# A transformer block on eight cores: bf16 copies of the FFN and output weights, LayerNorm sums on VectorE, and the residual added by DMA

## Chip, cores and metric

One Trainium2 chip, all 8 cores, one program on each. Every core works on one sequence of the batch of 8 (2048 tokens of 4096 channels), with the same weights, and talks to no other core. The metric is the device time in microseconds of the slowest core.

## The reference

A block of two residual parts, each a LayerNorm, a sub-layer and a second LayerNorm on the sub-layer's output:

```python
x = x + _layernorm(_L0_attn_ref(_layernorm(x), Wqkv, bqkv, Wo, bo))
x = x + _layernorm(_L0_ffn_ref(_layernorm(x), up, down, perm))
...
# attention: one head of width 1024
qkv = x @ Wqkv + bqkv;  q, k, v = split(qkv)
out = softmax(q @ k.T / 32) @ v @ Wo + bo
...
# FFN: 16 heads of 256 channels of the permuted input
t = x[:, perm].reshape(rows, 16, 256)
t = gelu(einsum('bhd,hdm->bhm', t, up))        # up: 16 x 256 x 1024
t = einsum('bhm,hmd->bhd', t, down)            # down: 16 x 1024 x 256
out = t.reshape(rows, 4096)[:, unperm]
```

Inputs and output are float32. The host has already permuted the channels of x, the weights and the bias.

## The kernel before

The kernel has no scheduler: it is written in three blocks, and in each block every engine has its own list of instructions, written out by hand, with semaphores between them. An engine works its list strictly in order, and a `wait_ge` in it holds everything behind it, DMA issues on the queues of SP (SyncE) and POOL (GpSimd) too. Between two blocks stands a barrier that all five engines must reach. A core handles 16 tiles of 128 rows (T = 16).

DMAs that change the type (float32 in DRAM to bf16 in SBUF) are issued by POOL. Plain copies and the transposing DMA are issued by SP.

**Block 1, LayerNorm 1 and Q, K, V (lines 169 to 326).** Per tile t, POOL loads `xb` (three buffers, L184). DVE (VectorE) sums it (`s1q`, L261) while ACT (ScalarE) squares it and sums that (`s2q`, L227; the squares themselves go into `h1` and are not used). DVE works out the variance from both (L263 to L273), ACT takes Ln and Exp for 1/sigma (L231, L233), DVE makes the bias (L277), ACT writes the normalized tile `h1` (L237). PE (TensorE) transposes it in four batches of eight (L305), and DVE copies each batch to `h1T` (L286). DVE's list takes up tile t+1 only behind the four copies of tile t. Then PE multiplies `h1T` with 24 weight slices `wbuf` (L321), which POOL loads two slices ahead (L194, of 1 MB as bf16). ACT adds the bias, and SP stores Q, K and V in DRAM scratch (L213).

**Block 2, attention (lines 364 to 648).** SP loads `kT` (L368), loads V by 16 transposing DMAs into `v_sb` (L373), and then the first query tile `qt` (L381). POOL loads the output weights `wo_sb` (eight casting DMAs of 1 MB each, L387), the bias `bo_sb` (L389) and the residual tiles `xr` (L395). PE starts when `kT` and the first `qt` are there. A loop over 16 query tiles follows: scores, softmax, transposes, times V, times Wo (L454), LayerNorm 2 and residual, and the store of the result `x1` as bf16 in DRAM scratch (L403, L408).

**Block 3, FFN (lines 679 to 930).** Four chunks of four row tiles (`FTS` = 4). Per chunk:
- SP loads the four `x1` tiles (`x1c`, L688, 4 MB). ACT normalizes each (L722), PE transposes (L836), DVE copies to `h2T` (L770).
- For each of 16 groups `gi`, PE does the up product (L854, 16 matmuls of 512 columns), ACT the GELU (L732), PE the down product (L871, 32 matmuls of 256 columns), DVE copies to `f_raw` and sums (L781). POOL loads `up_sb` and `dn_sb` of each group (L709, L711, four buffers, casting, 0.5 MB each as bf16); its list runs over all chunks, so it loads the first groups of the next chunk while the current chunk ends.
- The end of the chunk: ACT squares and sums four tiles (L740), Ln and Exp (L745, L748), then writes each normalized tile to one of two float32 buffers `outb` (L757); DVE adds `x1c` to it (L819, semaphore `sadd`); SP stores it (`out`, L695). A buffer of `outb` is written again only when its store has landed. SP's list has the next chunk's `x1c` load behind the four stores.

Of the kernel before, what the change touches and what calls it, by code (L numbers as in the profile page):

```python
# [9 lines left out]
BF16 = mybir.dt.bfloat16  # L10
# [27 lines left out]
def build_program(S=2048):  # L38
# [29 lines left out]
    x1_hh = nc.dram_tensor("x1_scr", [T, 128, C], BF16, kind="Internal").ap()  # L68

    with ExitStack() as gctx:  # L70
# [39 lines left out]
        s_q3 = Sem(gctx, nc, "a_sq3")  # L110
        s_v3 = Sem(gctx, nc, "a_sv3")
# [36 lines left out]
        with ExitStack() as ctx:  # L148
# [4 lines left out]
            wbuf = [E(nc.sbuf_tensor(f"wbuf{i}", [128, CT, 128], BF16)) for i in range(2)]  # L153
            qev = [E(nc.sbuf_tensor(f"qev{i}", [128, 512], BF16)) for i in range(4)]
# [14 lines left out]
            with nc.Block() as blk:  # L169
                @blk.gpsimd  # L170
                def _(g):
                    g.dma_start(out=identG[:], in_=id_h[:]).then_inc(s_id.h, 16)
                    s_id.n += 16
                    for name, dst, src in (("bq", bq_s, bq_h), ("bk", bk_s, bk_h),
                                           ("bv", bv_s, bv_h)):
                        d = g.dma_start(out=dst[:], in_=src[:])
                        sbl.inc(d, 16)
                    for ch in range(NQ):
                        for i in range(QTS):
                            t = ch * QTS + i  # L180
                            if t >= 3:
                                g.wait_ge(sh1.h, t - 2)
                                g.wait_ge(sx[t % 3].h, 16 * (t // 3))
                            d = g.dma_start(out=xb[t % 3][:],  # L184
                                            in_=x_h[t * 128:(t + 1) * 128, :])
                            sx[t % 3].inc(d, 16)
                        for f in range(24):
                            fg = ch * 24 + f
                            if fg >= 2:
                                g.wait_ge(smm.h, SC * (fg - 1))  # L190
                                g.wait_ge(swl[fg % 2].h, 16 * (fg // 2))
                            src = wq_h[f] if f < 8 else (
                                wk_h[f - 8] if f < 16 else wv_h[f - 16])
                            d = g.dma_start(out=wbuf[fg % 2][:], in_=src)  # L194
                            swl[fg % 2].inc(d, 16)

# [22 lines left out]
                def _(s):  # L219
                    s.wait_ge(sbl.h, 48)  # L220
                    for ch in range(NQ):
                        for i in range(QTS):
                            t = ch * QTS + i
                            if t >= 2:
                                s.wait_ge(stp.h, 4 * (t - 1))
                            s.wait_ge(sx[t % 3].h, 16 * (t // 3 + 1))
                            a = s.activation(h1[t % 2][:], xb[t % 3][:], AF.Square,  # L227
                                             accum_out=s2q[:, t:t + 1])
                            ssq.inc(a)
# [6 lines left out]
                            s.wait_ge(snm.h, t + 1)  # L236
                            a = s.activation(h1[t % 2][:], xb[t % 3][:], AF.Identity,  # L237
# [20 lines left out]
                def _(v):  # L258
                    for t in range(T):
                        v.wait_ge(sx[t % 3].h, 16 * (t // 3 + 1))  # L260
                        a = v.reduce_sum(s1q[:, t:t + 1], xb[t % 3][:], axis=AX.X)  # L261
# [4 lines left out]
                        v.wait_ge(ssq.h, t + 1)  # L266
# [61 lines left out]
        with ExitStack() as ctx:  # L328
# [35 lines left out]
            with nc.Block() as blk:  # L364
                @blk.sync
                def _(sy):
                    for dt in range(8):
                        d = sy.dma_start(out=kT[:, dt, :], in_=k_hh[dt])  # L368
                        skt.inc(d, 16)
                    for kt_i in range(T):  # L370
# [14 lines left out]
                def _(g):  # L385
                    for dt in range(8):
                        d = g.dma_start(out=wo_sb[:, dt, :], in_=wo_h[dt])  # L387
                        swo.inc(d, 16)
# [25 lines left out]
                def _(tn):  # L414
                    for t in range(T + 1):
# [28 lines left out]
                        if t >= 1:  # L444
                            tn.wait_ge(s_ote.h, t)
                            if t == 1:
                                tn.wait_ge(swo.h, swo.n)
                            for cq in range(8):
# [201 lines left out]
        with ExitStack() as ctx:  # L650
# [28 lines left out]
            with nc.Block() as blk:  # L679
                @blk.sync  # L680
                def _(sy):
                    for c in range(NF):
                        if c >= 1:
                            sy.wait_ge(sadd.h, FTS * c)
# [4 lines left out]
                        sxl.inc(d, 16)  # L689
                        for tl in range(FTS):  # L690
                            tg = c * FTS + tl
                            sy.wait_ge(sadd.h, tg + 1)
# [9 lines left out]
                def _(g):  # L702
                    for c in range(NF):
                        for gi in range(G):
                            gg = c * G + gi
                            if gg >= 4:
                                g.wait_ge(sdnt.h, FTS * (gg - 3))
                                g.wait_ge(swf[gg % 4].h, 32 * (gg // 4))
                            d = g.dma_start(out=up_sb[gi % 4][:], in_=up_h[gi])  # L709
                            swf[gg % 4].inc(d, 16)  # L710
                            d = g.dma_start(out=dn_sb[gi % 4][:], in_=dn_h[gi])  # L711
                            swf[gg % 4].inc(d, 16)
# [50 lines left out]
                def _(v):  # L763
                    for c in range(NF):
# [51 lines left out]
                        for tl in range(FTS):  # L816
                            tg = c * FTS + tl
                            v.wait_ge(snm4.h, tg + 1)
                            a = v.tensor_add(outb[tl % 2][:], outb[tl % 2][:],  # L819
                                             x1c[:, tl, :])  # L820
                            sadd.inc(a)
# [111 lines left out]
```

## Time and profile before

| | |
|---|---|
| median of 2 runs | 2662.51 us (2642.41 and 2682.62) |
| the profiled execution | 2642.06 us |
| its slowest core (core 6), first to last instruction | 2640.5 us |
| spans of the 8 cores | 2631.7 to 2640.5 us |
| granted TensorE clock of core 6, mean of the span | 0.845 |
| PE / ACT / DVE busy | 65% / 33% / 25% |
| moved by DMA per core | 229 MB, 87 GB/s |

A profiled line has the kernel's line number (L261), the engine, the operation and the tiles (written tile before the arrow, read tiles behind it). PEld is PE's loading of weights. SPq and POOLq are the DMA issues of SP and POOL. DMA bytes are those that are written, so a casting DMA of 1 MB reads 2 MB. A DMA's time is from its issue to its landing.

### The profile page before, as it was taken

The numbers are of one execution on the slowest core, as the hardware profiler recorded it, in microseconds if no ns is written. First come the engines' busy times: TensorE is split into PE (matmuls) and PEld (weight loads), VectorE is DVE, ScalarE is ACT, GpSimd is POOL, SyncE is SP. The second block draws the span as 40 slices with busy tenths as digits, with TensorE's granted clock in tenths as the row PEclk, the third lists the DMA queues.
The fourth block names the chain that finished last, engine by engine and source line by source line (L and its number), as shares of the span: only waits on it lengthen the run. The fifth ranks groups of instructions, "written<-read, shape, count | busy, mean of one in ns | idle before, by whom it ended". The sixth has DMA issues, their size and how long they took to land. (4 is left out here: it accounts for less than half of the span.)

```text
span 2640.5 us, 25354 instructions; the slowest of 8 cores (2631.7 to 2640.5 us)
## 1 busy us (share of the span) xinstructions
PE 1718.5 (65%) x9433; PEld 905.4 (34%) x9600; DVE 647.9 (25%) x1396; ACT 873.6 (33%) x706; POOL 113.3 (4%) x217
## 2 busy tenths in 40 slices
PE   1224999999999802776767676734942961880791
PEld 1212444444444301332323232312631641550561
DVE  4453000000000000334343444432232223223223
ACT  4544101101010000233232424234564554544655
POOL 0000000000000000000000000000100110110010
PEclk7556999999999955998889898877976995995996
DMA  6443233232332296113131312106964775586373
GB/s 96 67 77 50 52 57 61 50 68 51 57 63 50 54 190 104 40 37 72 37 72 36 72 37 56 44 34 142 140 124 167 128 128 191 96 137 214 65 128 127
DMA packets 83271, 229.24 MB, mean 87 GB/s; under 512 B 38976, under 2 KB 51264, under 8 KB 68688
## 3 DMA queue, kind: packets, MB, share of 16 engines
q0 software_dynamic: 30224, 152.10, 33.2%
q1 hardware_dynamic: 52928, 75.51, 9.0%
q8 instruction: 80, 1.31, 0.2%
q14 instruction: 39, 0.32, 0.0%
HBM read 295.74 MB, written 62.91 MB: 136 GB/s over the span
## 5 line engine op out<-in xcount | busy, mean ns | idle before, releaser
L321 PE MATMUL ps_q<-h1T,wbuf 128*128 128x512 bf16 x3010 | 659.8, 379 | 3.4 <-issue 0.2
L321 PEld LDWEIGHTS ps_q<-h1T,wbuf 128*128 128x128 bf16 x3072 | 300.7, 98 | 362.4 <-issue 0.3
L454 PE MATMUL ps_p<-wo_sb,oT 128*128 128x512 bf16 x1002 | 250.3, 412 | 174.9 <-DVE oT L502 173.3
L732 ACT ACTIVATE midT<-ps_m 128x1024 bf16<-128x1024 f32 x256 | 248.4, 1021 | 219.0 <-PE ps_m L854 218.7
L854 PE MATMUL ps_m<-h2T,up_sb 128*128 128x512 bf16 x968 | 238.8, 378 | 44.1 <-ACT midT L732 36.2
L871 PE MATMUL ps_f<-dn_sb,midT 128*128 128x256 bf16 x2048 | 233.4, 273 | 0.0
L506 DVE TENSOR_REDUCE negmax<-ps_s 128x1 f32<-128x2048 f32 x16 | 36.5, 2282 | 795.1 <-PE ps_s L438 795.1
L836 PE MATMUL ps_t<-identG,h 128*128 128x128 bf16 x512 | 43.7, 245 | 285.3 <-ACT h L722 274.1
L454 PEld LDWEIGHTS ps_p<-wo_sb,oT 128*128 128x128 bf16 x1024 | 106.0, 105 | 318.7 <-issue 217.9
L871 PEld LDWEIGHTS ps_f<-dn_sb,midT 128*128 128x128 bf16 x2048 | 200.3, 98 | 36.1
L781 DVE TENSOR_SCALAR_CACHE_REDUCE f_raw<-ps_f 128x256 bf16<-128x256 f32 x256 | 98.6, 422 | 399.5 <-PE ps_f L871 399.3
L438 PE MATMUL ps_s<-kT,qt 128*128 128x512 bf16 x501 | 115.3, 386 | 117.1 <-DMA qt<-q_scr 116.5
L305 PE MATMUL ps_t<-identG,h 128*128 128x128 bf16 x512 | 58.2, 303 | 192.6 <-ACT h L237 191.2
L854 PEld LDWEIGHTS ps_m<-h2T,up_sb 128*128 128x128 bf16 x1024 | 90.1, 97 | 171.8 <-issue 95.5
L836 PEld LDWEIGHTS ps_t<-identG,h 128*128 128x128 bf16 x512 | 35.8, 110 | 293.8 <-issue 292.1
L520 DVE SCALAR_TENSOR_TENSOR pb<-ps_p,rs_t,bo_sb 128x512 bf16<-128x512 f32 x128 | 96.1, 751 | 135.7 <-PE ps_p L454 135.7
L613 ACT ACTIVATE o_sb<-ps_s 128x1024 bf16<-128x1024 f32 x16 | 16.4, 1024 | 320.6 <-PE ps_s L488 320.6
L305 PEld LDWEIGHTS ps_t<-identG,h 128*128 128x128 bf16 x512 | 49.8, 138 | 200.8 <-issue 199.5
L438 PEld LDWEIGHTS ps_s<-kT,qt 128*128 128x128 bf16 x512 | 50.0, 99 | 175.7 <-issue 120.5
L488 PE MATMUL ps_s<-v_sb,attnT 128*128 128x512 bf16 x256 | 98.1, 383 | 0.8
L484 PE MATMUL ps_s<-v_sb,attnT 128*128 128x512 bf16 x240 | 92.2, 384 | 0.0
L253 ACT ACTIVATE qev<-ps_q,bq_s 128x512 bf16<-128x512 f32 x32 | 22.0, 687 | 204.2 <-PE ps_q L321 204.2
(88 smaller groups left out, 1274.1 us busy)
## 6 DMA issues: line engine op xcount, KB each, us to landing
up_sb<-upw POOLq DMA_DIRECT2D x64, 512.0 KB, 5.5
dn_sb<-dnw POOLq DMA_DIRECT2D x64, 512.0 KB, 8.1
out<-outb SPq DMA_DIRECT2D x16, 2048.0 KB, 7.1
xb<-x POOLq DMA_DIRECT2D x16, 1024.0 KB, 10.4
xr<-x POOLq DMA_DIRECT2D x16, 1024.0 KB, 11.1
x_scr<-x1b POOLq DMA_DIRECT2D x16, 1024.0 KB, 4.7
x1c<-x_scr SPq DMA_DIRECT2D x4, 4096.0 KB, 20.9
wbuf<-wq POOLq DMA_DIRECT2D x8, 1024.0 KB, 11.4
```

The lines of the kernel that those rows point to most:

```text
L305: last = tn.transpose(ps_t[bg % 2][:, j, :], h1[t % 2][:, ct * 128:(ct + 1) * 128], identG[:])
L321: last = tn.matmul(ps_q[grp % 4][:], wbuf[fg % 2][:, ct, :], h1T[:, ct, s_i * 512:(s_i + 1) * 512], start=(ct == 0), stop=(ct == CT - 1))
L438: last = tn.matmul(ps_s[:, s_i * 512:(s_i + 1) * 512], qt[t % 2][:, dt, :], kT[:, dt, s_i * 512:(s_i + 1) * 512], start=(dt == 0), stop=(d ...
L454: last = tn.matmul(ps_p[pg % 3][:], oT[(t - 1) % 2][:, dt, :], wo_sb[:, dt, cq * 512:(cq + 1) * 512], start=(dt == 0), stop=(dt == 7))
L484: tn.matmul(ps_o[:, 0:512], src, v_sb[:, kt_i, 0:512], start=(kt_i == 0), stop=(kt_i == T - 1), skip_group_check=True)
L488: last1 = tn.matmul(ps_o[:, 512:1024], src, v_sb[:, kt_i, 512:1024], start=(kt_i == 0), stop=(kt_i == T - 1), skip_group_check=True)
L520: a = v.scalar_tensor_tensor(out=pb2[(t - 1) % 2][:, cq * 512:(cq + 1) * 512], in0=ps_p[pg % 3][:], scalar=rs_t[:, t - 1:t], in1=bo_sb[:, ...
L732: a = s.activation(midT[gi % 2][:, 2 * q:2 * q + 2, :], ps_m[q % 2][:], AF.Gelu)
L781: a = v.tensor_scalar(out=f_raw[:, tt, gi * 256:(gi + 1) * 256], in0=ps_f[bank][:, (tt % 2) * 256:(tt % 2) * 256 + 256], scalar1=1.0, scal ...
L836: last = tn.transpose(ps_t3[bg % 2][:, j, :], h2[tg % 2][:, ct * 128:(ct + 1) * 128], identG[:])
L854: last = tn.matmul(ps_m[q % 2][:, mi, :], up_sb[gi % 4][:, kt_i, mt, :], h2T[:, 2 * gi + kt_i, :], start=(kt_i == 0), stop=(kt_i == 1))
L871: last = tn.matmul(ps_f[bank][:, (tt % 2) * 256:(tt % 2) * 256 + 256], midT[gp % 2][:, mt, tt * 128:(tt + 1) * 128], dn_sb[gp % 4][:, mt, ...
```

## The change

It has four parts.

1. In block 1, DVE sums `xb` by a `tensor_scalar` (times 1.0) with an accumulator in place of `reduce_sum`, and the squares by a `scalar_tensor_tensor` (xb times xb) with an accumulator; both write to a new bf16 scratch tile `vscr`. ACT's Square is gone, and with it the wait of DVE on it. ACT's wait on the transposes (`stp`) stands before its Identity now.
2. At the end of block 1, POOL issues 40 DMAs from DRAM to DRAM that cast `wo`, `up` and `dn` to bf16 copies in DRAM scratch, and waits for all of them (`s_wc`). They are 8 x 1 MB and 32 x 0.5 MB as written.
3. In block 2, `wo_sb` is loaded from the bf16 copy by SP, between `kT` and the transposing DMAs. In block 3, `up_sb` and `dn_sb` are loaded from the bf16 copies by SP, behind the chunk's `x1c` and ahead of its stores.
4. In block 3, DVE's add of the residual is gone. POOL issues two accumulating DMAs per tile instead (2048 columns each), which read `x1` from DRAM (bf16) and add it into `outb` (float32) in SBUF; SP's store waits for both (`s_acc`). The wait ahead of the next `x1c` load is now on the normalized tiles `h2` of the chunk before.

```diff
@@ block 1, gpsimd, behind the wbuf loads
+                    for dt in range(8):
+                        d = g.dma_start(out=wo_bf[dt], in_=wo_h[dt])
+                        s_wc.inc(d, 16)
+                    for gi in range(G):
+                        d = g.dma_start(out=up_bf[gi], in_=up_h[gi])
+                        s_wc.inc(d, 16)
+                        d = g.dma_start(out=dn_bf[gi], in_=dn_h[gi])
+                        s_wc.inc(d, 16)
+                    g.wait_ge(s_wc.h, s_wc.n)
@@ block 1, scalar
-                            if t >= 2:
-                                s.wait_ge(stp.h, 4 * (t - 1))
-                            s.wait_ge(sx[t % 3].h, 16 * (t // 3 + 1))
-                            a = s.activation(h1[t % 2][:], xb[t % 3][:], AF.Square,
-                                             accum_out=s2q[:, t:t + 1])
-                            ssq.inc(a)
@@ block 1, vector
-                        a = v.reduce_sum(s1q[:, t:t + 1], xb[t % 3][:], axis=AX.X)
+                        a = v.tensor_scalar(out=vscr[:], in0=xb[t % 3][:],
+                                            scalar1=1.0, scalar2=None,
+                                            op0=ALU.mult, op1=ALU.add,
+                                            accum_out=s1q[:, t:t + 1])
+                        qch_v.rt(v, a)
+                        a = v.scalar_tensor_tensor(out=vscr[:], in0=xb[t % 3][:],
+                                                   scalar=1.0, in1=xb[t % 3][:],
+                                                   op0=ALU.mult, op1=ALU.mult,
+                                                   accum_out=s2q[:, t:t + 1])
                         qch_v.rt(v, a)
...
-                        v.wait_ge(ssq.h, t + 1)
@@ block 2, sync, between the loads of kT and v_sb
+                    for dt in range(8):
+                        d = sy.dma_start(out=wo_sb[:, dt, :], in_=wo_bf[dt])
+                        s_wol.inc(d, 16)
@@ block 2, gpsimd
-                    for dt in range(8):
-                        d = g.dma_start(out=wo_sb[:, dt, :], in_=wo_h[dt])
-                        swo.inc(d, 16)
@@ block 3, sync
-                            sy.wait_ge(sadd.h, FTS * c)
+                            sy.wait_ge(sh2.h, FTS * c)
                             sy.wait_ge(sxl.h, 16 * c)
...
                         d = sy.dma_start(out=x1c[:], in_=src)
                         sxl.inc(d, 16)
+                        for gi in range(G):
+                            gg = c * G + gi
+                            if gg >= 4:
+                                sy.wait_ge(sdnt.h, FTS * (gg - 3))
+                                sy.wait_ge(swf[gg % 4].h, 32 * (gg // 4))
+                            d = sy.dma_start(out=up_sb[gi % 4][:], in_=up_bf[gi])
+                            swf[gg % 4].inc(d, 16)
+                            d = sy.dma_start(out=dn_sb[gi % 4][:], in_=dn_bf[gi])
+                            swf[gg % 4].inc(d, 16)
...
-                            sy.wait_ge(sadd.h, tg + 1)
+                            sy.wait_ge(s_acc[tg % 2].h, 32 * (tg // 2 + 1))
@@ block 3, gpsimd: the weight loads are gone, and there stands
+                            g.wait_ge(snm4.h, tg + 1)
+                            if tg >= 2:
+                                g.wait_ge(s_acc[tg % 2].h, 32 * (tg // 2))
+                            d = g.dma_start(out=outb[tl % 2][:, 0:2048],
+                                            in_=x1_hh[tg][:, 0:2048],
+                                            accum_op=ALU.add)
+                            s_acc[tg % 2].inc(d, 16)
+                            d = g.dma_start(out=outb[tl % 2][:, 2048:C],
+                                            in_=x1_hh[tg][:, 2048:C],
+                                            accum_op=ALU.add)
+                            s_acc[tg % 2].inc(d, 16)
@@ block 3, vector
-                            v.wait_ge(snm4.h, tg + 1)
-                            a = v.tensor_add(outb[tl % 2][:], outb[tl % 2][:],
-                                             x1c[:, tl, :])
-                            sadd.inc(a)
```

POOL's list around the end of block 1, before. `q_smm` counts finished products, `q_swl` landed weights; the row with `barrier` is the barrier between the blocks:

```order
L194 DMA wbuf<-wv 128x4096 [waits q_smm,q_swl1]
L169 UNCONDITIONAL_BRANCH
L384 UNCONDITIONAL_BRANCH [waits barrier_Pool_Activation_PE_DVE_SP_gather]
L387 DMA wo_sb<-wo 128x4096 x8
L389 DMA bo_sb<-bo 128x4096
L395 DMA xr<-x 128x4096 x2
```

And now, its beginning (15 more pairs of `up_bf` and `dn_bf` follow before the barrier, which waits for them):

```order
L201 DMA wbuf<-wv 128x4096 [waits q_smm,q_swl1]
L204 DMA wo_bf<-wo 32x16384 x8
L207 DMA up_bf<-upw 16x16384
L209 DMA dn_bf<-dnw 16x16384
L207 DMA up_bf<-upw 16x16384
```

The eight casting loads of `wo_sb` have moved off POOL's place behind the barrier, and 40 DRAM-to-DRAM casts stand before it.

SP's list at the start of block 2, before:

```order
L365 UNCONDITIONAL_BRANCH [waits barrier_Pool_Activation_PE_DVE_SP_release]
L368 DMA kT<-k_scr 128x2048 x8
L373 DMA_TRANSPOSE v_sb<-v_scr 128x1024 x16
L381 DMA qt<-q_scr 128x8x128 x2
L381 DMA qt<-q_scr 128x8x128 [waits a_ssc,a_sq0]
```

And now:

```order
L384 UNCONDITIONAL_BRANCH [waits barrier_Pool_Activation_PE_DVE_SP_release]
L387 DMA kT<-k_scr 128x2048 x8
L390 DMA wo_sb<-wo_bf 128x4096 x8
L395 DMA_TRANSPOSE v_sb<-v_scr 128x1024 x16
L403 DMA qt<-q_scr 128x8x128 x2
```

`wo_sb` stands ahead of the transposes and of the first query tile, for which PE waits.

SP's list at the end of a chunk in block 3, before (`f_sadd` counts DVE's adds, `f_sost` landed stores, `f_sxl` landed loads of `x1c`):

```order
L695 DMA out<-outb 128x4096 [waits f_sadd] x2
L695 DMA out<-outb 128x4096 [waits f_sadd,f_sost0]
L695 DMA out<-outb 128x4096 [waits f_sadd,f_sost1]
L688 DMA x1c<-x_scr 128x4x4096 [waits f_sadd,f_sxl]
L695 DMA out<-outb 128x4096 [waits f_sadd,f_sost0]
```

And now (`f_sacc` counts landed accumulating DMAs, `f_sh2` normalized tiles, `f_sdnt` down products, `f_swf` landed weights):

```order
L724 DMA out<-outb 128x4096 [waits f_sacc0]
L724 DMA out<-outb 128x4096 [waits f_sacc1]
L724 DMA out<-outb 128x4096 [waits f_sacc0,f_sost0]
L724 DMA out<-outb 128x4096 [waits f_sacc1,f_sost1]
L708 DMA x1c<-x_scr 128x4x4096 [waits f_sh2,f_sxl]
L715 DMA up_sb<-up_bf 128x2048 [waits f_sdnt,f_swf0]
L717 DMA dn_sb<-dn_bf 128x2048
```

The next `x1c` load still stands behind all four stores of the chunk, and the weights of the next chunk behind that load.

## Rows read from the trace of the kernel before

**Rows 1.** Busy time by stage: PE, PEld, DVE, ACT, POOL, granted clock, DMA share, GB/s.
```profile
0.00:250.00 250.00, 57.36 (x506) 49.20 (x507) 122.84 (x158) 126.26 (x81) 12.04 (x26) 0.62 0.50 76
...
917.00:1030.00 113.00, 0.00 (x0) 0.00 (x0) 0.00 (x0) 0.00 (x0) 5.82 (x11) 0.50 1.00 180
...
1779.00:2640.00 861.00, 498.26 (x3528) 326.29 (x3584) 223.56 (x676) 440.00 (x336) 67.72 (x128) 0.82 0.62 137
```

**Rows 2.** Timeline of one tile of LayerNorm 1: start us, us, engine, line.
```profile
29.62 4.41 DVE L261 TENSOR_REDUCE s1q<-xb 128x1 f32<-128x4096 bf16 x1
...
35.90 3.80 ACT L237 ACTIVATE h<-xb,nmrq,rstdq 128x4096 bf16<-128x4096 bf16 x1 [0.36 <-DVE nmrq L277]
39.61 3.60 ACT L227 ACTIVATE h<-xb 128x4096 bf16<-128x4096 bf16 x1
...
44.23 4.41 DVE L261 TENSOR_REDUCE s1q<-xb 128x1 f32<-128x4096 bf16 x1
```

**Rows 3.** Groups of DVE, shapes apart: count, busy us, mean ns, idle before.
```profile
L781 DVE TENSOR_SCALAR_CACHE_REDUCE f_raw<-ps_f 128x256 bf16<-128x256 f32 x256 | 98.6, 422 | 399.5 <-PE ps_f L871 399.3
L520 DVE SCALAR_TENSOR_TENSOR pb<-ps_p,rs_t,bo_sb 128x512 bf16<-128x512 f32 x128 | 96.1, 751 | 135.7 <-PE ps_p L454 135.7
L819 DVE TENSOR_TENSOR outb<-outb,x1c 128x4096 f32<-128x4096 f32 x16 | 70.5, 4424 | 43.0 <-ACT outb L757 43.0
L568 DVE TENSOR_TENSOR x1b<-x1b,xr 128x4096 bf16<-128x4096 bf16 x16 | 36.7, 2292 | 65.3 <-ACT x1b L632 65.3
```

**Rows 4.** Timeline around the first barrier and PE's start in block 2.
```profile
859.50 0.53 POOL L194 DMA_DIRECT2D wbuf<-wv  x1 [27.10 <-PE ps_q L321]
917.33 5.38 SPq L368 DMA_DIRECT2D kT<-k_scr  x8
...
922.76 103.26 SPq L373 DMA_TRANSPOSE v_sb<-v_scr  x16
...
1030.63 9.85 PE L438 MATMUL ps_s<-kT,qt 128*128 128x512 bf16 x31 [116.48 <-DMA qt<-q_scr]
```

**Rows 5.** DMA queues in 917 to 1030: packets, MB, share of 16 engines.
```profile
q0 software_dynamic: 1584, 11.54, 60.7%
q1 hardware_dynamic: 19540, 8.77, 39.1%
```

**Rows 6.** DMA queues, the FFN's body, 1850 to 1940, casting weight loads alone.
```profile
q0 software_dynamic: 3417, 12.42, 89.8%
```

**Rows 7.** DMA queues, 2000 to 2017: a plain load of x1c, last store beside it.
```profile
q1 hardware_dynamic: 640, 5.78, 94.0%
```

**Rows 8.** DMA between 1975 and 1996, three stores of outb, in 40 slices.
```profile
GB/s 0 0 0 0 499 499 499 499 499 250 250 499 499 499 499 468 250 281 499 499 499 499 0 0 0 0 0 0 0 0 0 0 499 499 499 31 468 0 218 281
q1 hardware_dynamic: 368, 5.51, 69.8%
```

**Rows 9.** Chain of waits at the first chunk's start and its end: start us, us, what.
```profile
1779.55 26.05 DMA x1c<-x_scr
...
1967.85 3.81 ACT outb L757
1971.75 3.65 DVE outb L819
1976.09 4.43 DVE outb L819
1980.58 7.10 DMA out<-outb
1987.76 3.81 ACT outb L757
1991.67 4.44 DVE outb L819
1996.71 20.68 DMA x1c<-x_scr
```

**Rows 10.** The FFN's body: same columns as Rows 1.
```profile
1850.00:1930.00 80.00, 74.67 (x505) 48.74 (x513) 16.33 (x84) 40.49 (x42) 10.59 (x20) 1.00 0.90 139
```

More of the change, by code:

```diff
@@ L68, in build_program @@
     x1_hh = nc.dram_tensor("x1_scr", [T, 128, C], BF16, kind="Internal").ap()
+    wo_bf = nc.dram_tensor("wo_bf", [8, 128, C], BF16, kind="Internal").ap()
+    up_bf = nc.dram_tensor("up_bf", [G, 128, 2048], BF16, kind="Internal").ap()
+    dn_bf = nc.dram_tensor("dn_bf", [G, 128, 2048], BF16, kind="Internal").ap()
     with ExitStack() as gctx:
@@ L110, in build_program @@
         s_q3 = Sem(gctx, nc, "a_sq3")
+        s_wc = Sem(gctx, nc, "q_swc")
+        s_wol = Sem(gctx, nc, "a_swol")
+        s_acc = [Sem(gctx, nc, f"f_sacc{i}") for i in range(2)]
         s_v3 = Sem(gctx, nc, "a_sv3")
@@ L153, in build_program @@
             wbuf = [E(nc.sbuf_tensor(f"wbuf{i}", [128, CT, 128], BF16)) for i in range(2)]
+            vscr = E(nc.sbuf_tensor("vscr", [128, C], BF16))
             qev = [E(nc.sbuf_tensor(f"qev{i}", [128, 512], BF16)) for i in range(4)]
@@ L236, in _ @@
                             s.wait_ge(snm.h, t + 1)
+                            if t >= 2:
+                                s.wait_ge(stp.h, 4 * (t - 1))
                             a = s.activation(h1[t % 2][:], xb[t % 3][:], AF.Identity,
@@ L447, in _ @@
                                 tn.wait_ge(swo.h, swo.n)
+                                tn.wait_ge(s_wol.h, s_wol.n)
                             for cq in range(8):
@@ L703, in _ @@
                     for c in range(NF):
[L704 to L712, printed above, removed]
+                        for tl in range(FTS):
+                            tg = c * FTS + tl
+                            g.wait_ge(snm4.h, tg + 1)
[9 more added lines that the diff above has]
+                            s_acc[tg % 2].inc(d, 16)
                 @blk.scalar
@@ L815, in _ @@
                         sn4.inc(a)
-                        for tl in range(FTS):
-                            tg = c * FTS + tl
-                            v.wait_ge(snm4.h, tg + 1)
-                            a = v.tensor_add(outb[tl % 2][:], outb[tl % 2][:],
-                                             x1c[:, tl, :])
-                            sadd.inc(a)
                 @blk.tensor
```

## The prediction

> **What bounds the kernel now.** I read the busy time by stage first. No one engine bounds the span: it is a row of stages with a bound each. In the first 250 us (LayerNorm 1) PE is busy for 57 us and the DMAs half the time, so a chain of waits sets the pace [rows 1]. From 917 to 1030 no engine computes at all and the DMA share is 1.00: that stage is a load [rows 1]. In the FFN PE is busy for 498 of 861 us [rows 1], but within the body of a chunk for 74.7 of 80 us at full clock, with the casting weight loads at a DMA share of 0.90 beside it [rows 10]. So the body is PE's, and the loss is at the ends of the chunks. Then I read the timeline of one LayerNorm tile, the timeline around the barrier, the chain at a chunk's end and, for prices, the DMA queues of a few stretches.
>
> **Part 1, the sums of LayerNorm 1.** A tile repeats every 44.23 - 29.62 = 14.6 us, from one DVE sum to the next [rows 2]. In it DVE's sum (4.41), the small operations, ACT's Identity (3.80) and then transposes and copies stand in a row, since DVE takes the next tile only behind the four copies. ACT's Square (3.60, at 39.61) lies beside PE and DVE: taking it away gives nothing. The new square-sum goes into DVE's list, into the row. Neither new form stands in the trace with 4096 bf16 elements. For the square-sum the nearest rows are: the same operation on 512 elements at 751 ns, of the same kind as 4096 float32 elements of a two-input operation at 4.42 us; and the bf16 add at 2.29 us [rows 3]. The same operation took more than a nanosecond per element, so I take 4.5 us with its accumulator read. For the plain sum, the same form on 256 elements took 422 ns [rows 3], also above a nanosecond each: I take 4.4 us and some 0.2 us for its accumulator read and wait. So a tile gets 4.7 us longer, and 16 tiles **+75 us**. Bounds: both sums at 2.29 us give 2 x 2.29 - 4.41 + 0.2 = 0.4 us a tile, +6; a little below, -10, if they are faster still.
>
> **Part 2, the bf16 copies.** POOL reaches them at 860, behind its last `wbuf` load [rows 4], and nobody passes the barrier before they have landed; block 1 now ends at 917. Written are 8 + 16 = 24 MB (25.2 in the rows' units), read 50.3. Price one: casting loads alone wrote 12.42 MB in 0.898 x 90 = 81 us, 154 GB/s [rows 6], so 164 us. Price two: here the written side lies in DRAM too, 75.5 MB in all. A plain load with a bit of a store beside it moved 5.78 MB in 0.94 x 17 = 16 us, 362 GB/s, all of it touching DRAM once [rows 7]; the cast at 154 reads 308 GB/s, not far below. If DRAM traffic is what binds, 75.5 / 0.362 = 209 us. I take 205, since both rows sit so near one another that the common limit looks like DRAM and not the casting. It starts behind the last `wbuf` (some 7 us), ends at about 867 + 205 + 2 = 1074, and 1074 - 917 = **+157 us** is exposed. Ends: 164 us gives +116; the cast's own 308 GB/s on 75.5 MB is 245 us and gives +197. Only its first 50 us have cover.
>
> The Trainium skill's HBM Reference, in Specifications (TRN2), gives about 358 GB/s as a core's share of its memory when both cores of a pair run. The 362 GB/s of the plain load agree with it [rows 7], while the bursts of 499 GB/s in the stores do not look bound by it [rows 8]. By that figure the copies would take an estimated 211 us.
>
> **Part 3, loads from the copies.** Start of block 2: PE waits 113 us, all DMA time [rows 4, 5]. The casting queue had 0.607 x 113 = 68.6 us for 11.54 MB, the plain one 44.2 us [rows 5]. Left of the first are 3.15 MB (`bo_sb` and two `xr`), 18.7 us at the same price; the second gets 8.4 MB more, 23 us at 362 GB/s [rows 7]. 18.7 + 44.2 + 23.2 = 86 against 113. `wo_sb` now stands ahead of transposes and `qt`, so PE waits for it, but it waited for the casts before as well: all DMAs drained before the transposes could. I keep part of the 27 back for landing times: **-20 us** (0 to -28). In block 3 the first `x1c` took 26 us beside casting weights, against 20.7 later [rows 9]: **-5 us**, as the weights now queue behind it. Behind `x1c` group 0 needs about 3 us more, and PE has some 20 us of normalizing and transposes first, so the lost prefetch costs nothing. In the body no PE time waits for weights [rows 10], so halving their reads gives nothing; if I am wrong, 80 - 74.7 us a stretch, at most 6.6% of 4 x 122 us, 32 us.
>
> **Part 4, the residual by DMA.** From the first `outb` to the next `x1c` issue the chain takes 1996.7 - 1967.9 = 28.9 us: write, add, add, store, write, add [rows 9]. Now each add is a DMA behind ACT. A tile reads 1.05 MB of `x1` and 2.1 MB of `outb` and writes 2.1 MB. By the cast's 308 GB/s read [rows 6] the transfer takes 10.2 us, plus some 2 to land. With ACT's first write at 0: the first add lands at 16, the second, queued behind it, at 26; store 0 lands at 24, store 1 at 33.6; ACT writes tile 2 until 28 and tile 3 until 37.4; their adds land at 40 and 50; `x1c` is issued at 51, 22 us later than before. DVE's add (4.4 us) is gone from the path, and the last chunk has the same chain to its last store. Four chunks: **+88 us**. Below, stores run at up to 499 GB/s [rows 8]: an add in 4.2 + 2 us makes the chain 31.6 us, +11 for all four. Above, an accumulating transfer of twice the cast's price (20 us) issues `x1c` at about 86: +228.
>
> **The sum.** 2642.1 (this execution, 1.5 outside its span) + 75 + 157 - 20 - 5 + 88 = **2937 us**, +11%. The median of the two runs, 2662.5, lies halfway between 2642.4 and 2682.6; the forecast is for an execution like the profiled one.
>
> **The rivals.**
> - *The copies move at the casting price.* For it: at share 0.90 the engines spend their time on the cast [rows 6], and whole rows of 64 KB are gentle. Against it: DRAM now takes the writes. 164 us, so 2937 - 41 = 2896.
> - *The DVE sums run in a fast mode.* For it: the bf16 add takes 2.29 us where float32 takes 4.42 [rows 3]. Against it: both sums carry an accumulator, and the two such forms in the rows ran slowly, though from PSUM. The plain sum alone at 2.29: -34, 2903. The Trainium skill's VectorE: DVE Perf Modes, in The perf-mode tier table, has `tensor_scalar` on bf16 in SBUF at four elements a cycle, an estimated 1.2 us for 4096, and a reduce at one; no row here shows the form with an accumulator, and by it the total would be about 2886.
> - *The accumulating DMA is slow*, at twice the cast's price or more: it reads what it then writes. No row of this kernel shows one. 2937 - 88 + 228 = 3077.
> - *Weights bind the body after all*: 2937 - 32 = 2905.
> - *The DMAs run at the stores' pace* (this ends on the other side). Place: POOL's queue at 860 and behind each `outb`. At 499 GB/s written [rows 8] the copies take 51 us and end within block 1's last 57; adds cost +11. Then 2642 + 75 + 0 - 25 + 11 = 2703, 1.5% above the median, no measurable change. It decides if the copies land before about 930. Against it: nothing that casts moved faster than 168 GB/s in any stretch [rows 5, 6].
>
> **How the numbers follow.** Forecast 0.43, copies cheap 0.16, DVE fast 0.12, slow accumulate 0.20, body bound 0.04, stores' pace 0.05. The first five are slower by over 2% (about what a measurement of this kernel can tell from no change): 0.95. The last is within it, 0.04, and 0.01 is left for faster, which needs fast sums and a hidden copy together. Cases can add up: cheap copies with a fast plain sum and quicker adds (-41 - 34 - 77) give 2785; the slow add with dear copies passes 3100. Range 2780 to 3090.
>
> **What would show each step.** LayerNorm tiles at 19.3 us apart, with a square-sum of 4.4 to 4.5 us. POOL's copies landing near 1150 (1074 and 75 of part 1), and no compute between block 1's end and then. PE's start in block 2 some 93 us behind the barrier, not 113. `outb` to `x1c` issue 51 us, not 29. The body's groups still 7.6 us. I am wrong if the copies take under 150 us, if a DVE sum takes 2.3 us or less, or if one add lands in under 8 us or over 20.

## The result and the profile after

The changed kernel is slower: ratio 1.129 to before, 95% interval 1.125 to 1.133. Its median over 12 runs is 3001.95 us, its profiled execution took 2981.75 us with a span of 2980.2 us, 339.7 us more than the span before. Forecast were 2937 us and +295. (In some executions a few cores are granted a lower TensorE clock and take longer; the ratios and the times compared below leave the most disturbed executions out.)

The busy time by stage, as in [rows 1], now with the bare wait at the end of block 1 as a stage of its own (992 to 1185). The columns are PE, PEld, DVE, ACT, POOL, granted clock, DMA share, GB/s:

```profile
0.00:325.00 325.00, 58.27 (x505) 49.82 (x506) 194.24 (x206) 68.56 (x49) 12.05 (x26) 0.59 0.33 59
325.00:992.00 667.00, 663.67 (x3082) 300.96 (x3080) 1.29 (x2) 63.89 (x93) 30.77 (x62) 1.00 0.35 61
992.00:1185.00 193.00, 0.00 (x0) 0.00 (x0) 0.00 (x0) 2.06 (x3) 0.00 (x0) 0.50 0.95 108
1185.00:1274.00 89.00, 2.45 (x6) 0.87 (x7) 0.00 (x0) 0.00 (x0) 1.63 (x3) 0.50 0.94 230
1274.00:2020.00 746.00, 503.52 (x2427) 227.61 (x2425) 300.05 (x560) 241.36 (x193) 15.97 (x30) 0.86 0.19 48
2020.00:2980.00 960.00, 503.11 (x3584) 326.25 (x3584) 152.54 (x660) 439.65 (x336) 28.04 (x32) 0.79 0.47 158
```

The reader sees the whole result in it. LayerNorm 1 has gone from 250 to 325 us. The products take 667 us as before. Then stand 193 us in which PE and DVE do nothing and ACT works 2 us, while the DMAs are busy at 108 GB/s written. The load of block 2 got shorter, the attention did not change, and the FFN has gone from 861 to 960 us with PE busy as long as before.

The timeline of one LayerNorm tile, beside [rows 2]:

```profile
35.49 4.41 DVE L273 TENSOR_SCALAR_CACHE_REDUCE vscr<-xb 128x4096 bf16<-128x4096 bf16 x1
39.82 0.08 DVE L273 DVE_READ_ACCUMULATOR vscr<-xb 128x1 f32 x1
40.01 4.42 DVE L278 SCALAR_TENSOR_TENSOR vscr<-xb 128x4096 bf16<-128x4096 bf16 x1
...
46.24 3.80 ACT L249 ACTIVATE h<-xb,nmrq,rstdq 128x4096 bf16<-128x4096 bf16 x1 [0.36 <-DVE nmrq L296]
...
54.84 4.41 DVE L273 TENSOR_SCALAR_CACHE_REDUCE vscr<-xb 128x4096 bf16<-128x4096 bf16 x1
```

Both sums stand one behind the other, 4.41 and 4.42 us, and the tile repeats after 54.84 - 35.49 = 19.35 us.

The timeline around the barrier, beside [rows 4]:

```profile
934.02 0.53 POOL L201 DMA_DIRECT2D wbuf<-wv  x1 [27.10 <-PE ps_q L340]
934.54 3.89 POOL L204 DMA_DIRECT2D wo_bf<-wo  x8
...
953.22 0.49 POOL L209 DMA_DIRECT2D dn_bf<-dnw  x1
...
1185.38 5.39 SPq L387 DMA_DIRECT2D kT<-k_scr  x8
1190.81 25.52 SPq L390 DMA_DIRECT2D wo_sb<-wo_bf  x8
1216.36 51.08 SPq L395 DMA_TRANSPOSE v_sb<-v_scr  x16
...
1271.55 9.96 PE L457 MATMUL ps_s<-kT,qt 128*128 128x512 bf16 x32 [282.88 <-DMA qt<-q_scr]
```

POOL issues all copies within 20 us, the last at 953.2; SP can start block 2 only at 1185.4. The queues from 945 to 1170, beside [rows 5, 6]:

```profile
q0 software_dynamic: 1350, 24.25, 98.7%
q1 hardware_dynamic: 1174, 1.06, 1.6%
```

24.25 MB written in 225 us are 108 GB/s.

The chain at the end of the first chunk, beside [rows 9] (in this chain and the later ones pieces under 3 us are left out):

```profile
2198.61 7.50 ACT outb L791 x2
2207.15 17.10 DMA outb<-x_scr
2224.32 6.26 DMA out<-outb
2230.66 3.81 ACT outb L791
2235.58 18.09 DMA outb<-x_scr
2254.27 21.57 DMA x1c<-x_scr
```

From the first `outb` to the `x1c` issue it is 2254.27 - 2198.61 = 55.7 us, where it was 28.9. Where three DVE adds of about 4 us lay on the path, there are now two accumulating DMAs of 17 and 18 us. The first store takes longer too: it is issued at 2213.2, and ACT's third `outb`, which waits for it, starts 12.5 us later, at 2225.7; in [rows 9] a store on the path took 7.1 us.

The difference by stage, between the same events in both timelines (the first product, SP's first issue in blocks 2 and 3, PE's first product in block 2):

| term | forecast | measured |
|---|---|---|
| LayerNorm 1, to the first product (251.1 to 325.5) | +75 | +74.4 |
| first product to block 2 (666.2 to 859.9) | +157 | +193.7 |
| block 2's load (113.3 to 86.2) | -20 | -27.1 |
| attention (748.9 to 748.4) | 0 | -0.5 |
| FFN (861.0 to 960.3) | -5 + 88 | +99.3 |
| sum | +295 | +339.8 |

### The profile page after: what moved, and what is told of

Same layout as the page of the kernel before. It is cut to its first block and busy times, and to the rows that moved or that the text cites. A ratio compares the mean times of both kernels' runs of the same rounds, so it can differ in the third digit from the quotient of the medians.

```text
span 2980.2 us, 25593 instructions; the slowest of 8 cores (2958.6 to 2980.2 us)
## 1 busy us (share of the span) xinstructions
PE 1731.0 (58%) x9600; PEld 905.5 (30%) x9600; DVE 648.1 (22%) x1428; ACT 815.5 (27%) x674; POOL 88.5 (3%) x153
## 3 DMA queue, kind: packets, MB, share of 16 engines
q0 software_dynamic: 16656, 135.32, 25.2%
## 5 line engine op out<-in xcount | busy, mean ns | idle before, releaser
L883 PE MATMUL ps_m<-h2T,up_sb 128*128 128x512 bf16 x1024 | 245.2, 378 | 39.0 <-ACT midT L766 34.5
L324 PEld LDWEIGHTS ps_t<-identG,h 128*128 128x128 bf16 x512 | 50.3, 139 | 275.2 <-issue 273.9
L804 DVE COPY h2T<-ps_t 128x1024 bf16<-128x1024 bf16 x64 | 42.1, 688 | 287.5 <-PE ps_t L865 287.5
L504 PE MATMUL ps_s<-v_sb,attnT 128*128 128x512 bf16 x256 | 98.3, 384 | 0.0
L508 PE MATMUL ps_s<-v_sb,attnT 128*128 128x512 bf16 x256 | 98.1, 383 | 0.0
```

The lines of the kernel that those rows point to most:

```text
L324: last = tn.transpose(ps_t[bg % 2][:, j, :], h1[t % 2][:, ct * 128:(ct + 1) * 128], identG[:])
L504: tn.matmul(ps_o[:, 0:512], src, v_sb[:, kt_i, 0:512], start=(kt_i == 0), stop=(kt_i == T - 1), skip_group_check=True)
L508: last1 = tn.matmul(ps_o[:, 512:1024], src, v_sb[:, kt_i, 512:1024], start=(kt_i == 0), stop=(kt_i == T - 1), skip_group_check=True)
L883: last = tn.matmul(ps_m[q % 2][:, mi, :], up_sb[gi % 4][:, kt_i, mt, :], h2T[:, 2 * gi + kt_i, :], start=(kt_i == 0), stop=(kt_i == 1))
```

## The experiments

**e1: part 1 undone.** The diff of part 1 backwards: `reduce_sum` on DVE, Square on ACT.

> The changed kernel with part 1 undone: LayerNorm 1 takes its sum by reduce_sum on DVE and its squares on ACT again. Theory (the square-sum lies in DVE's row of work): the tiles of LayerNorm 1 come 14.6 us apart again and the span falls by 75 us, from 2980 to about 2905. Rival (the two new forms cost nothing by themselves, the later start of block 1's products is given back elsewhere): a fall of less than 40 us.

Measured 2897.1 us, span 2895.5, 85 us less, 10 more than expected. The first product starts at 251.24 again, to the microsecond where it stood before, so part 1 itself is worth 74 us. The 10 beyond it are spread over the stages behind the first product: on the slowest cores of the two traces 4 us up to block 2's start, 3 in its load and the attention, 4 in the FFN. The cores of one execution differ by as much (the FFN takes 942 to 957 us on the eight cores of e1, 949 to 960 in the changed kernel), so they show nothing about part 1. The rival falls.

**e2: part 4 undone.**

```diff
-                            sy.wait_ge(sh2.h, FTS * c)
+                            sy.wait_ge(sadd.h, FTS * c)
...
-                            sy.wait_ge(s_acc[tg % 2].h, 32 * (tg // 2 + 1))
+                            sy.wait_ge(sadd.h, tg + 1)
...
+                            v.wait_ge(snm4.h, tg + 1)
+                            a = v.tensor_add(outb[tl % 2][:], outb[tl % 2][:],
+                                             x1c[:, tl, :])
+                            sadd.inc(a)
```

> The changed kernel with part 4 undone: DVE adds the residual from x1c, SP's store and the next x1c load wait for that add. Theory (the accumulating DMAs lie in the chain at each chunk's end and hold up each other and the stores): the chain from the first outb to the next x1c issue is 29 us again in place of 56, and the span falls by 4 x 27 = 107 us, to about 2873. Rival (the weights, now issued behind x1c with no prefetch, are what makes the chunk ends long): the chain shortens, but the next chunk's first product starts later behind x1c than 20 us, and the span falls by less than 60 us.

Measured 2872.8 us, 109 less (107 expected). The chain of the first chunk's end:

```profile
2192.92 3.81 ACT outb L773
2196.82 3.65 DVE outb L835
2201.16 4.43 DVE outb L835
2205.66 7.16 DMA out<-outb
2212.90 3.81 ACT outb L773
2216.81 4.44 DVE outb L835
2221.85 22.82 DMA x1c<-x_scr
```

2221.85 - 2192.92 = 28.9 us, as before the change, although the weights of the next chunk still come through SP behind `x1c`. From the first `outb` to the next chunk's first up product it is 71.5 us, against 69.5 before and 97.0 in the changed kernel: the lost prefetch is worth at most these 2 us a chunk, and the accumulating DMAs the rest.

**e3: the same copies in short rows.** The bf16 copies get 64 columns of padding, which keeps the rows from being joined:

```diff
-    wo_bf = nc.dram_tensor("wo_bf", [8, 128, C], BF16, kind="Internal").ap()
+    wo_bf = nc.dram_tensor("wo_bf", [8, 128, C + 64], BF16,
+                           kind="Internal").ap()[:, :, 0:C]
```

> The changed kernel with 64 columns of padding behind each row of the bf16 copies, so that a copying DMA is 128 rows of 4096 or 2048 elements and not 32 or 16 rows of 16384. Same bytes. Theory A (bytes that touch DRAM bind, 75.5 MB at some 320 GB/s): the copies still take about 237 us, block 2 starts near 1185, the span stays at 2980. Theory B (the long rows bind: each engine reads 64 KB and then writes it): the copies take 165 to 210 us, block 2 starts at 1110 to 1155, the span falls by 30 to 75 us; and the stores of V beside them land in under 10 us, not in 20 to 29.

Measured 2975.5 us, and SP starts block 2 at 1184.56. The queues of e3 from 945 to 1170:

```profile
q0 software_dynamic: 5538, 24.27, 98.4%
q1 hardware_dynamic: 1156, 1.05, 1.7%
```

Four times the packets, the same 24.27 MB in the same 225 us: the rows' length is not what binds, theory A stands. One thing did depend on the rows, as the last expectation had it: how long a store of V takes beside the copies. The stores of V issued in this stretch (median landing in us at the end) in the changed kernel:

```profile
v_scr<-qev SPq DMA_DIRECT2D x7, 128.0 KB, 87.4
```

and in e3:

```profile
v_scr<-qev SPq DMA_DIRECT2D x7, 128.0 KB, 29.0
```

That is longer than the 10 us I had expected, but three times shorter. With the long rows ACT waited 94.8 us in four stalls for stores of V; with the short ones not at all. It costs nothing in either, since all this lies ahead of the copies' end.

**e4: the same casts into SBUF.** Onto the kernel before, at the end of block 1, written to the free tiles `xb` and `h1`:

```diff
+                    bufs = [xb[0], xb[1], xb[2], h1[0], h1[1]]
+                    for k in range(24):
+                        b = bufs[k % 5]
+                        if k >= 5:
+                            g.wait_ge(s_cb[k % 5].h, s_cb[k % 5].n)
+                        if k < 8:
+                            d = g.dma_start(out=b[:], in_=wo_h[k])
...
```

> The kernel before, and at the end of block 1 POOL also casts the same weights (50.3 MB read, 25.2 written) into the free tiles of block 1 in SBUF, at most five MB at a time, and waits for them; nobody uses them. The DRAM traffic is 50.3 MB in place of 75.5. Theory A (DRAM traffic at some 320 GB/s binds): about 158 us, of which some 50 beside the last products, so the span is 2640 + 108 = about 2750. The casting price of the rows (154 GB/s written) gives the same, 164 us and 2755. If it takes over 200 us, the cast itself is what is slow, and neither the DRAM side nor the rows' length.

Measured 2751.1 us, 111.5 more than its neighbour before (108 expected). SP starts block 2 at 1031.69, 114 us later than in [rows 4]. The queues of e4 from 920 to 1020:

```profile
q0 software_dynamic: 4590, 17.05, 102.9%
```

The casts end at about 1024, some 157 us behind the last `wbuf` load (158 expected). 17.05 MB in 100 us are 171 GB/s written and 341 read. In the changed kernel 108 written and 216 read make 323 GB/s. Counted in bytes that touch DRAM the two differ by 5%; counted in bytes written they differ by a factor of 1.6. What the copies pay for is their DRAM side. That all bytes that touch DRAM cost the same is the simplest reading of these two numbers, but they are only two: the 25.2 MB written to DRAM add some 80 us (237 against 157), 315 GB/s, beside 320 for the 50.3 MB read. Yet stores by themselves wrote at up to 499 GB/s in bursts [rows 8], so not every written byte costs that much; this was not followed up.

**e5: no accumulation.** `accum_op=ALU.add` is taken from both DMAs, so that they write `x1` over `outb`; the FFN's part is missing from the output.

> The changed kernel with the two DMAs per tile as plain casting loads of x1 over outb (no add, so the FFN's part is left out of the output). Theory (an accumulating DMA costs by what it reads, 1.05 MB of x1 and 2.1 MB of outb; without the second it is short): the first one of a chunk lands in 6 to 7 us in place of 10.2, the chain from outb to x1c issue is 42 to 46 us in place of 56, and the span falls by 40 to 55 us. Rival (it costs by the 2.1 MB written, and the accumulation is free): it lands in 9 to 10 us and the span falls by less than 10 us.

Measured 2932.8 us, 49 less, as expected; the chain and the first DMA lie just outside their expected ranges. The chain in e5:

```profile
2192.08 7.50 ACT outb L789 x2
2200.60 8.12 DMA outb<-x_scr
2208.79 10.20 DMA out<-outb
2219.07 3.81 ACT outb L789
2223.97 8.96 DMA outb<-x_scr
2233.53 24.58 DMA x1c<-x_scr
```

41.5 us in place of 55.7: the DMAs on the path take 8 and 9 us in place of 17 and 18. The store of the first tile is issued 7.7 us behind the first DMA (10.2 with accumulation, 2203.0 to 2213.2); in both kernels the second tile's DMAs start 3.7 us behind the first's, so neither number is of a DMA alone. So the accumulation itself costs, and it costs more where two tiles and a store run beside one another. Even the plain casting load is no match for the add: 41.5 us against 28.9.

**e6: the copies spread over the products.** POOL issues one MB of copies behind each `wbuf` load (rows as in e3):

```diff
                             swl[fg % 2].inc(d, 16)
+                            if f < 8:
+                                d = g.dma_start(out=wo_bf[f], in_=wo_h[f])
+                                s_wc.inc(d, 16)
+                            else:
+                                d = g.dma_start(out=up_bf[f - 8],
+                                                in_=up_h[f - 8])
...
```

> The changed kernel (with the padded rows of e3) with the copies spread: behind each of the 24 wbuf loads POOL issues one MB of copies, in place of all 24 MB behind the last. Theory (the copies cost only what lies behind block 1's last product, and the products run beside a DMA share of 0.29): block 1 ends with its products, and of the 193 us of bare waiting at least 185 go: span about 2790. Rival (copies beside the products delay the wbuf loads or the stores of Q, K and V and so PE): PE waits in block 1, and the span falls by less than 150 us.

Measured 2787.9 us, 194 less. The stages of e6:

```profile
325.00:992.00 667.00, 660.78 (x3016) 301.07 (x3076) 1.27 (x2) 65.95 (x96) 31.67 (x60) 1.00 0.56 89
992.00:1090.00 98.00, 9.94 (x31) 3.72 (x32) 1.49 (x1) 0.00 (x0) 1.61 (x3) 0.53 0.85 209
```

The products keep their 667 us with the DMA share at 0.56 (0.29 in the kernel before, 0.35 in the changed one), and block 2 begins at 992.8. The whole cost of the copies came from their place on POOL's list, behind the last `wbuf` load.

**e7: e6 with parts 1 and 4 undone.** What is left of the change is the copies and the loads from them.

> As e6, with parts 1 and 4 undone too, so that the bf16 copies and the loads from them are all that is left of the change. By the terms measured so far: 2980 - 75 - 107 - 190 = about 2608 against 2640 for the kernel before, a ratio of 0.988: the start of block 2 is 27 us shorter and the first x1c 10 us. Rival (weights off POOL's prefetch cost at the chunk ends what block 2's start gives): a ratio of 0.995 or more.

Two of its executions took 2612.6 and 2613.4 us, beside 2640.3 to 2650.9 for six of the kernel before in the same job: about 0.988. From two runs this is no more than a hint, but it lies 4.6 us from what the terms add up to, and the terms come from traces.

**e8: e7 with `x1c` loaded by tile.**

```diff
+                            if c + 1 < NF:
+                                sy.wait_ge(sh2.h, FTS * (c + 1))
+                                sy.wait_ge(sxt[tl].h, 16 * (c + 1))
+                                d = sy.dma_start(out=x1c[:, tl, :],
+                                                 in_=x1_hh[tg + FTS])
+                                sxt[tl].inc(d, 16)
```

> As e7, with the x1c load of the next chunk cut in four, one MB behind each store of the chunk that ends, each tile with its own semaphore. Theory (between chunks PE waits for one 4 MB load behind the last add): ACT's first tile of the next chunk starts right behind its last outb, some 25 us earlier in each of three places: about 75 us below e7, 2535, a ratio to before of 0.96. Rival (the small loads compete with the stores, and the weights of the next chunk, behind them on SP, become what PE waits for): less than 45 us below e7.

Measured 2565.6 to 2572.7 us in four runs, ratio to before 0.971 (0.969 to 0.974). It has the lowest ratio of the kernels here. Against e7 it is 45 us, not 75, at the rival's edge. The timeline at the first chunk's end shows where the rest went:

```profile
1922.85 7.49 ACT L777 ACTIVATE outb<-f_raw,nmr,rstd 128x4096 f32<-128x4096 bf16 x2 [0.36 <-DVE nmr L830]
...
1952.45 3.80 ACT L777 ACTIVATE outb<-f_raw,nmr,rstd 128x4096 f32<-128x4096 bf16 x1 [8.72 <-DMA out<-outb]
1956.16 7.48 ACT L742 ACTIVATE h<-x1c,nmr,rstd 128x4096 bf16<-128x4096 bf16 x2
...
1973.84 3.80 ACT L742 ACTIVATE h<-x1c,nmr,rstd 128x4096 bf16<-128x4096 bf16 x1 [5.53 <-DMA x1c<-x_scr]
```

ACT's fourth `outb` is 10 us later than in [rows 9] (29.6 behind the first, not 19.9; 26.4 to 29.6 over all cores and the three chunk ends), because a load of `x1c` stands between the stores it waits for, and the fourth tile of the next chunk waits for its own load once more.

**e9: the kernel before with `x1c` by tile alone.**

> The kernel before with the x1c loads by tile alone (no copies, casting weight loads on POOL as before). It tells how much of e8 needs the bf16 copies. Theory: the 75 us come here too, 2565, a ratio of 0.972, and the copies are worth 37 us on top. Rival (the prefetched casting loads beside the small x1c loads hold them up): less than 50 us.

Ratio 0.984 (0.980 to 0.987), not the 0.972 expected, its fastest run at 2596.0 us: 44 us here too, as from e7 to e8. The rival's number is right, but not its reason, since e8 has no casting loads there and gains no more. The bf16 copies are worth the remaining 28 us (2568.3 against 2596.0).

**e10: the change with the next `x1c` ahead of the stores.** The load block moves from the top of SP's loop to behind the chunk's weights, with `sh2` of the running chunk as its wait.

> The changed kernel with the next chunk's x1c load taken from behind the four stores on SP's list to ahead of them: x1c is free once the chunk's four h2 are written, since the residual comes from DRAM now. Theory (the load's place in SP's list, not its semaphore, keeps it late): ACT starts the next chunk's h2 right behind its fourth outb, 36 us behind the first, not 77; the weights, still behind the stores, then hold PE up for 5 to 10 us. The span falls by 3 x 30 to 3 x 40, to 2860 to 2890. Rival (ACT's fourth outb is later too, since nothing else changed the stores): less than 60 us.

Measured 2893.5 us, 88 less, just short of the range expected. ACT and PE in e10:

```profile
2194.00 7.49 ACT L795 ACTIVATE outb<-f_raw,nmr,rstd 128x4096 f32<-128x4096 bf16 x2 [0.36 <-DVE nmr L848]
...
2226.37 3.80 ACT L795 ACTIVATE outb<-f_raw,nmr,rstd 128x4096 f32<-128x4096 bf16 x1 [1.42 <-DMA out<-outb]
2230.08 7.47 ACT L760 ACTIVATE h<-x1c,nmr,rstd 128x4096 bf16<-128x4096 bf16 x2
...
2262.00 3.57 PE L887 MATMUL ps_m<-h2T,up_sb 128*128 128x512 bf16 x8 [13.48 <-DMA dn_sb<-dn_bf]
```

ACT begins the next chunk at 36.1 us, as expected, and then PE waits 13.5 us for the weights that still stand behind the stores (41.5 us in the three places together, more than the 5 to 10 each that I had put). The change had freed `x1c` early, but had left its load where that brings nothing.

**e11: e10, four weight groups ahead of the stores as well, the copies spread, part 1 undone.**

> e10 with the first four weight groups of the next chunk ahead of the stores too, the copies spread as in e6, and part 1 undone; the residual stays with the accumulating DMAs. By the terms so far: 2980 - 193 - 75 - 3 x 41 = 2589, a ratio to before of 0.980. Rival (the accumulating DMAs' 27 us a chunk stay visible in part): 2610 or more, a ratio of 0.988.

Ratio 0.988 (0.977 to 0.999), profiled run 2614.4 us. Cores 0 and 1 were granted 0.838 and 0.836 of the clock and took 2607.7 and 2612.8 us, the other six 0.849 to 0.855 and 2578.1 to 2589.6. The six agree with the 2589 expected; the slowest core agrees with the rival's number, but not by the rival's cause. Cores 0 and 1 issue block 3's first `x1c` load at 1773.7 and 1776.0, the others between 1747.0 and 1751.2: their 22 to 29 us are lost ahead of block 3, where no accumulating DMA runs (granted clock from 1500 to 1746, in the attention: 0.76 on core 1, 0.84 on core 5). From there to the end all eight take 830 to 838 us. From the first `outb` to the next up product it is 56.1 us on the slowest core, and 55.2 to 57.2 on all (97.0 on the changed kernel's slowest core, 69.5 before, 60.0 in e8), since the accumulating DMAs run beside the next chunk's start. Only the last chunk still pays for them: 61 us from its first `outb` to the end, where it was 35.5.

**e12: e8 with the first two loads behind the second store.**

> e8 with the first two x1c tile loads behind the second store, not the first behind the first. In e8 the first store landed in 16.8 us where it took 7.1 before, since a load of x1c stood between the two stores. Theory (the mixed load delays the buffer that ACT waits for): the first store lands in some 8 to 11 us, ACT's third and fourth outb come 5 to 9 us earlier, and three places give 15 to 35 us: 2535 to 2550, a ratio of 0.962 to 0.966. Rival (the loads are then late in their turn): no change, 2566.

Ratio 0.980 (0.969 to 0.992), which does not tell it from e8. The timelines show more. First a correction to the expectation: the store that took 16.8 us in e8 was the second (issued at 1935.59, waited for until 1952.45), the first took 8.7. ACT's third and fourth `outb`, and its last tile of the next chunk, on the slowest core:

```profile
1976.98 3.80 ACT L779 ACTIVATE outb<-f_raw,nmr,rstd 128x4096 f32<-128x4096 bf16 x1 [8.26 <-DMA out<-outb]
1986.17 3.80 ACT L779 ACTIVATE outb<-f_raw,nmr,rstd 128x4096 f32<-128x4096 bf16 x1 [5.39 <-DMA out<-outb]
...
2015.42 3.80 ACT L744 ACTIVATE h<-x1c,nmr,rstd 128x4096 bf16<-128x4096 bf16 x1 [8.32 <-DMA x1c<-x_scr]
```

The chunk's end began at 1961.23 there. The fourth `outb` comes at 24.9 us, 4.7 earlier than in e8; the third only 1.3 earlier. The last tile comes at 54.2, 3.2 later, and the first up product at 63.2, not 60.0. But this core was granted a clock of 0.829, and e8's 0.854, and this is the longest such stretch of the trace. The mean over the eight cores and three chunk ends is fairer: the fourth `outb` at 24.1 us (27.2 in e8), the first up product at 59.6 (59.1 in e8). So the rival was right: what the stores gain, the loads lose, and nothing is left.

## Why the prediction was right, and where it was off

**Part 1** was right in mechanism and size. DVE's list is the row that sets a tile's pace, ACT's Square lay beside it, and both new forms run at over a nanosecond per element, 4.41 and 4.42 us (4.4 and 4.5 forecast). The fast-mode rival is out. The Trainium skill's VectorE: DVE Perf Modes (The perf-mode tier table) gives `tensor_scalar` on bf16 four elements a cycle; with an accumulator it ran as another operation, at the reduce's 4.41 us, and the measurement decides.

**Part 2** was right in mechanism and mis-sized in its price: the term "75.5 / 0.362 = 209 us", taken as 205 without a further row. The copies took from about 941 (behind `wbuf`) to 1178, some 237 us, which is 75.5 MB at 319 GB/s. That is near the upper end I had written down (245 us at the cast's own 308 GB/s). I had two rows for the rate of DRAM traffic and took that of a plain load; the one of the casting queue was nearer in kind. The other 5 us of the 37 that were missing lie between the last landing (1178) and SP's start (1185.4), where I had put 2 us. Theory A rests on e3 and e4: same time with four times the packets, and nearly the same DRAM bytes per second with the written side in SBUF; it is a price that fits, and e4's open point on the writes stays. The Trainium skill's HBM Reference (Specifications (TRN2)) puts a core's share at about 358 GB/s; the 323 and 341 GB/s of the two runs stay under it by 5 to 10%. Whether the limit is the memory that two cores share or each core's own path to it was not tried. The rival of the casting price would have ended 73 us earlier; it is e4's case, not this one's.

**Part 3** had its sign right and was 7 us too careful: 86.2 us of load, and 86 was the sum before I kept part of it back for landing times. The first `x1c` landed in 16.3 us, where I had put 20.7, as nothing stood ahead of it. The body's groups kept their 7.6 us with the DMA share down from 0.90 to 0.42 at the same 138 GB/s written (80 us from 2080), so the rival of a weight-bound body is out.

**Part 4** had its chain right: 55.7 us against 51. A single accumulation was cheaper than priced (the first tile landed in 10.2 us, against 12.2), but the ones that lie on the path took 17 to 18, since the second tile's ran beside the first tile's and its store. I had let the second queue behind the first and had left the store's share out; the first store lengthened in its turn, to 12.5 us, where I had put 8.

The other side, a kernel within 2%, would have needed copies at 499 GB/s written; they ran at 108.

## What to carry to other kernels

A conversion made once and used often is worth only its saving where loads are the bound (here 27 us at one place, since the FFN's weights were hidden anyway), and it costs nothing only if it is issued beside work that leaves the DMAs free: the same 24 MB cost 193 us behind the last product and nothing between the products. Before work is moved off an idle engine, look at the row in which the new engine's list stands, and price a DRAM-to-DRAM copy by the bytes that touch DRAM on both sides, at the rate of the nearest casting row (308 GB/s forecast 245 us here, 237 were measured). When a change frees a buffer earlier, the load into it must also move up in its queue's list, and so must everything behind it that is needed next.

## What the runs showed that I had not expected

- How long a small store takes depends on the rows of another queue's copies: a 128 KB store of V landed in 87 us (median) beside copies in 64 KB rows, and in 29 us beside the same bytes in short rows, with 1.6 to 1.7% of the DMA time in both.
- An accumulating DMA of bf16 into 2.1 MB of float32 in SBUF took about 2.5 us more than a plain cast of the same size for the first tile of a chunk, beside which the second tile's starts 3.7 us later (10.2 against 7.7 us), and about twice as long where two tiles and a store overlap (17 to 18 against 8 to 9 us). None ran alone in these kernels.
